# A gated cross-attention layer with a routed feed-forward on one core: the third results table given up, experts 4 and 5 sharing a tile, and the residual and expert 7 reordered at the end

**Profiler page.** How to read it: one execution, slowest core, us unless ns; L and a number is a source line. 1 busy time by engine, 2 the same in 40 slices (tenths; PEclk the granted TensorE clock), 3 DMA queues, 4 the chain that set the end, 5 groups by cost and what they waited for, 6 DMA issues and landing times.

```text
span 136.0 us, 2256 instructions
## 1 busy us (share of the span) xinstructions
PE 121.4 (89%) x694; PEld 83.7 (62%) x694; DVE 103.6 (76%) x268; ACT 74.3 (55%) x135; POOL 80.8 (59%) x134
## 2 busy tenths in 40 slices
PE   5998989899989999999998989999799999988910
PEld 2443845355545647653447747898599999975610
DVE  5599947757575655469999998796499999986952
ACT  4923676183454073708743798672697778811300
POOL 6769869999998442104088887860077667762000
PEclk9999999999999999999999999999999999999995
DMA  3999987002250000000049911113821011038325
GB/s 98 258 217 225 221 230 230 0 5 70 87 154 0 5 0 0 0 0 2 0 148 281 303 52 40 60 40 80 176 80 38 14 37 53 32 44 282 81 110 154
DMA packets 20282, 13.27 MB, mean 98 GB/s; under 512 B 3388, under 2 KB 17997, under 8 KB 20272
## 3 DMA queue, kind: packets, MB, share of 16 engines
q1 hardware_dynamic: 17984, 10.11, 30.1%
q0 software_dynamic: 1024, 1.86, 3.9%
q10 hardware_dynamic: 1264, 1.18, 2.6%
HBM read 7.78 MB, written 5.58 MB: 98 GB/s over the span
## 4 chain that ended last, share of the span: by engine, by line
PE 42%; DVE 16%; POOL 13%; DMA 13%; issue 10%; POOLq 1%; SPq 1%; ACT 1%; DVEq 0%
PE av L984 6%; PE turn L928 6%; PE sc L1253 5%; DVE top L1379 5%; POOL slots L588 5%; PE av L992 4%; DMA last_results<-p,result_of 4%; PE turn L941 3%; PE sc L1269 3%; DMA late<-last_results 3%; DMA X<-x 2%; PE turn L947 2%; DMA parts_all<-slots 2%; DMA slots<-rows,slot_of 2%; POOL shared L515 2%
## 5 line engine op out<-in xcount | busy, mean ns | idle before, releaser
L1379 DVE TENSOR_REDUCE top<-turn 128x3 fp32r<-128x462 f32 (+2 forms) x44 | 26.2, 606 | 13.6 <-PE turn L928 7.4
L731 ACT ACTIVATE p_all<-sc 128x1024 f32<-128x1024 f32 x16 | 15.5, 1022 | 16.5 <-PE sc L960 16.5
L928 PE MATMUL turn<-shared,q_all 128*128 128x462 f32 (+2 forms) x44 | 20.4, 468 | 2.4 <-DVE top L1379 0.8
L588 POOL DMA_INDIRECT slots<-rows,slot_of x16 | 17.6, 1100 | 8.2 <-issue 7.6
L637 POOL DMA_INDIRECT results<-p,result_of x13 | 14.6, 1124 | 13.0 <-DVE p L1668 8.6
L1253 PE MATMUL sc<-q_all,w_all 128*128 128x320 f32 x96 | 17.9, 323 | 0.0
L805 ACT ACTIVATE late<-sc,B 128x320 f32<-128x320 f32 x32 | 14.9, 522 | 2.1 <-PE sc L1253 2.0
L928 PEld LDWEIGHTS turn<-shared,q_all 128*128 128x128 f32 x44 | 8.3, 189 | 10.8 <-ACT q_pack_all L694 3.8
L1253 PEld LDWEIGHTS sc<-q_all,w_all 128*128 128x128 f32 x96 | 14.2, 188 | 1.1 <-DVE q_all L1658 0.6
L1685 DVE TENSOR_TENSOR shared<-late,shared 128x640 fp32r<-128x640 f32 x16 | 13.1, 822 | 0.3
L579 POOL TENSOR_SCALAR_AFFINE_SELECT p_all<-p_all 128x512 f32<-128x512 f32 x7 | 4.5, 637 | 7.8 <-ACT p_all L731 7.8
(11 more groups left out here) (257 smaller groups left out, 284.2 us busy)
## 6 DMA issues: line engine op xcount, KB each, us to landing
W<-w SPq DMA_DIRECT2D x8, 256.0 KB, 3.6
p_all<-w SPq DMA_DIRECT2D x8, 256.0 KB, 5.3
slots<-slot SPq DMA_DIRECT2D x1, 1386.0 KB, 10.8
results<-zeros SPq DMA_DIRECT2D x2, 512.0 KB, 9.5
parts_all<-slots SPq DMA_DIRECT2D x5, 198.0 KB, 2.9
X<-x SPq DMA_DIRECT2D x2, 256.0 KB, 3.5
last_results<-zeros SPq DMA_DIRECT2D x1, 512.0 KB, 6.2
xn_all<-results SPq DMA_DIRECT2D x2, 256.0 KB, 4.9
```

What stands on the lines that cost most here:

```text
L588: nc.gpsimd.indirect_dma_start(out=slots, out_offset=bass.IndirectOffsetOnAxis(ap=slot_of[:, c:c + 1], axis=0), in_=rows[:, t, :], in_offs ...
L731: act.activation(p0[:, t, heads, :], sc[:, heads, :], ACT.Exp, scale=SCALE).then_inc(sc_free, 1)
L928: mm = pe.matmul(o, qT[:, 0, b, qt * P:qt * P + P], kTr[:, b, h0:h0 + nh, 0:keys], start=True, stop=(qt >= 2), skip_group_check=True)
L1379: dve.tensor_reduce(top[:, qt, h0:h0 + nh, 3 * HD], ps[:, 0:nh * keys].rearrange("p (h k) -> p h k", h=nh), AX.X, ALU.max).then_inc(turn_f ...
```

**Starting point.**

| | us |
|---|---|
| median of 3 runs | 137.53 (137.47 to 139.25) |
| profiled execution | 137.86 |
| its span | 136.0 |
| busy in the span | PE 121.4, DVE 103.6, POOL 80.8, ACT 74.3 |

**Reference program.**

```
x = x + tanh(g_xattn) * attention(layernorm(x), ctx)
x = x + tanh(g_ffn)   * moe(layernorm(x))
```

```
onehot = one_hot(top2(softmax(xt @ Wr)), E)
rank   = cumsum(onehot, axis=0)
keep   = (rank <= capacity) * onehot
w      = einsum('tk,tke->te', topv, keep)
h      = gelu(einsum('td,edf->etf', xt, W1) + b1)
y      = einsum('etf,efd->etd', h, W2) + b2
out    = einsum('te,etd->td', w, y)
```

**Patch.**

1. `last_results` goes: its zeroing, its semaphores, its two loads, and its two additions of 512 columns. Expert 5 scatters into `results`. The four loads of `choice_rows` now wait for all scatters of experts 0 to 5.
2. `BEHIND` becomes (1, 3, 5, 7): expert 4 has two tiles, so POOL issues 15 scatters instead of 16, and PE turns one tile less for expert 4. Six small memsets of POOL and one waited step go.
3. The residual is added on PE: `add_residual(h)` multiplies `X` (512 columns, float32) with the identity into `sc`'s bank h, and `turn_sums` becomes four float32 matmuls with the identity that accumulate on it, instead of four transpositions. DVE adds the two choices to each other (two adds of 512 columns, the second with a step behind it) and then the bank to that (four of 256 as before).
4. PE: expert 5's results are turned after chunk 1 of `up(7)` instead of after chunk 2; the first half of `down(7)` is put ahead of `turn_results(6)`; the first matmuls of `pick_results(6)` are no longer ahead of `turn_results(7)`.
5. DVE: `results_out(5)` moves ahead of the second half of `split_hidden(6)`; `mark_tokens(6, 1)` moves from before expert 6's split to after `split_results(6)`; `mark_tokens(7, 0)` moves behind `split_results(7)`.
6. ACT: `add_bias(7)` comes ahead of the wait for the scatters.

The core of the diff:

```diff
-BEHIND = (1, 3, 7)
+BEHIND = (1, 3, 5, 7)
...
             for n in range(2):
-                sp.wait_ge(back[n], 16 * tiles_sent(STORED - n))
+                sp.wait_ge(back[n], 16 * tiles_sent(STORED + n))
             for h in range(2):
                 tiles = slice(QT * h, QT * h + QT)
                 sp.dma_start(choice_rows[:, 0, tiles], res_d[:, 0, tiles]).then_inc(choice_in[0][h], 16)
-            sp.wait_ge(h_split, 2 * E)
-            sp.wait_ge(last_back, 16 * ST)
-            sp.dma_start(last_rows[:, 0:QT], last_d[:, 0:QT]).then_inc(last_in[0], 16)
...
-                table, places, landed = (results, TOPK * T, back[e % 2]) if e < STORED - 1 else (last_results, T, last_back)
-                if e == STORED - 1:
-                    pool.wait_ge(last_laid, 16)
...
+            add_bias(E - 1)
             for n in range(2):
-                act.wait_ge(back[n], 16 * tiles_sent(STORED - n))
+                act.wait_ge(back[n], 16 * tiles_sent(STORED + n))
...
-            add_bias(E - 1)
             act.wait_ge(h_split, 2 * E)
-            act.wait_ge(last_back, 16 * ST)
-            act.dma_start(last_rows[:, QT:NT], last_d[:, QT:NT]).then_inc(last_in[1], 16)
...
-                    if finished is not None and c == FC - 2:
+                    if finished is not None and c == (1 if e == E - 1 else FC - 2):
                         turn_results(finished)
...
-                pe.wait_ge(h_ready, FC * E)
                 for n in range(QT):
-                    mm = pe.transpose(sc[:, h, n * P:n * P + P], sumT[:, h, n * P:n * P + P], identf[:, :])
+                    mm = pe.matmul(sc[:, h, n * P:n * P + P], sumT[:, h, n * P:n * P + P], identf[:, :], start=False,
+                                   stop=True, skip_group_check=True)
                 mm.then_inc(sum_turned, 1)
 
+            def add_residual(h):
+
+                pe.wait_ge(h_ready, FC * (E - 1) + h + 1)
+                pe.matmul(sc[:, h, :], identf[:, :], X[:, QT * h:QT * h + QT, :].rearrange("p n d -> p (n d)"),
+                          start=True, stop=False, skip_group_check=True)
+
+            down(E - 1, range(FC // 2))
             turn_results(E - 2)
-            down(E - 1)
-            pick_results(E - 2, 0, range(1))
+            down(E - 1, range(FC // 2, FC))
+            add_residual(0)
             turn_results(E - 1)
-            pick_results(E - 2, 0, range(1, tiles_of(E - 2)))
+            pick_results(E - 2, 0)
             pick_results(E - 2, 1)
+            add_residual(1)
...
                 for k in range(TOPK):
                     dve.wait_ge(choice_in[k][h], 16)
-                    step(dve.tensor_tensor(fin[:, tiles, :], fin[:, tiles, :], choice_rows[:, k, tiles], ALU.add))
+                last = dve.tensor_tensor(choice_rows[:, 0, tiles], choice_rows[:, 0, tiles], choice_rows[:, 1, tiles],
+                                         ALU.add)
+            step(last)
...
-                if at == 0:
-                    whole = slice(QT * h, QT * h + QT)
-                    dve.wait_ge(last_in[h], 16)
-                    step(dve.tensor_tensor(fin[:, whole, :], fin[:, whole, :], last_rows[:, whole], ALU.add))
                 dve.wait_ge(sum_turned, h + 1)
-                dve.tensor_tensor(fin[:, tiles, :], fin[:, tiles, :], sc[:, h, at * P:(at + n) * P].rearrange(
+                dve.tensor_tensor(fin[:, tiles, :], choice_rows[:, 0, tiles], sc[:, h, at * P:(at + n) * P].rearrange(
                     "p (n d) -> p n d", n=n), ALU.add).then_inc(fin_ready, 1)
```

More of the change, by code:

```diff
@@ L112, in build @@
         results = nc.dram_tensor("results", (TOPK * T, D), F32, kind="Internal").ap()
-        last_results = nc.dram_tensor("last_results", (T, D), F32, kind="Internal").ap()
         X = sb("X", [P, NT, D])
@@ L244, in build @@
         token_row = W1[:, :, :].rearrange("p n f -> p (n f)")
-        last_rows = late[:, 2 * QT * P:2 * QT * P + NT * D].rearrange("p (n d) -> p n d", n=NT)
         sumT = late[:, 0:2 * QT * P].rearrange("p (h q) -> p h q", h=2)
@@ L324, in build @@
         back = [sem(f"back{n}") for n in range(2)]
-        last_back, last_laid = sem("last_back"), sem("last_laid")
-        last_in = [sem(f"last_in{h}") for h in range(2)]
         token_ready, pick_ready, y_split = sem("token_ready"), sem("pick_ready"), sem("y_split")
@@ L335, in build @@
         res_d = results.rearrange("(g p n) d -> p g n d", g=TOPK, p=P)
-        last_d = last_results.rearrange("(p n) d -> p n d", p=P)
         NPIECES = 4
@@ L421, in _ @@
             for e in range(E):
-                if e == 2:
-                    sp.dma_start(last_d, zeros[:, :].unsqueeze(1).to_broadcast([P, NT, D])).then_inc(last_laid, 16)
                 if 2 <= e < SPLIT_FIRST:
@@ L604, in _ @@
                     step(pool.memset(table_row[:, :, 1:ST], float(T)))
[L605 to L614, removed]
+                    behind = slice(1, E, 2)
+                    pool.memset(chosen_first[0:LAST, behind, 0:1], 0.0)
+                    pool.memset(table_row[0:LAST, behind, 0:1], float(T))
+                    pool.memset(chosen_first[0:CAP - LAST, behind, 1:2], 1.0)
+                    pool.memset(table_row[0:CAP - LAST, behind, 1:2], 0.0)
+                    pool.memset(chosen_first[0:CAP - P, 0:E:2, 1:2], 1.0)
+                    step(pool.memset(table_row[0:CAP - P, 0:E:2, 1:2], 0.0))
                     pool.wait_ge(pool_step, steps[0])
@@ L637, in _ @@
                     nc.gpsimd.indirect_dma_start(
-                        out=table, out_offset=bass.IndirectOffsetOnAxis(ap=result_of[0:m, e, n:n + 1], axis=0),
+                        out=results, out_offset=bass.IndirectOffsetOnAxis(ap=result_of[0:m, e, n:n + 1], axis=0),
                         in_=y[0:m, e % 2, n, :], in_offset=None,
-                        bounds_check=places - 1, oob_is_err=False).then_inc(landed, 16)
+                        bounds_check=TOPK * T - 1, oob_is_err=False).then_inc(back[e % 2], 16)
         @block.scalar
@@ L1743, in _ @@
             mark_tokens(6, 0)
-            mark_tokens(6, 1)
-            split_hidden(6)
+            split_hidden(6, (0,))
             results_out(5)
+            split_hidden(6, (2,))
             split_hidden(7)
@@ L1749, in _ @@
             split_results(6)
-            mark_tokens(7, 0)
+            mark_tokens(6, 1)
             results_out(7)
             split_results(7)
+            mark_tokens(7, 0)
             mark_tokens(7, 1)
```

**Predicted.** Bound: two DMAs, then DVE's additions. Landing 2.6 and earlier scatter 1.2, less doubled load 1.8, plus 0.2 of DVE's row: -2.2 us; 137.86 becomes 135.66, median 0.33 below, 135.3 us (range 134.5 to 136.6).

**Effect.** Faster: a run takes 1.1% less time than it did.

| | before | after |
|---|---|---|
| median, us | 137.92 (137.47 to 139.25, 6 runs) | 136.44 (136.11 to 136.70, 6 runs) |
| profiled execution, us | 137.86 | 136.11 |
| its span, us | 136.0 | 133.9 |
| outside the span, us | 1.86 | 2.21 |

The ratio is 0.9886, 95% interval 0.9859 to 0.9913: about 1.5 us faster, which is within the 2%. (Medians are over all executions shown; the ratios leave out those that were over 1.5% slower than the fastest of the same kernel.) The forecast was 135.3 us and 2.2 us less than before; 136.44 lies in its range of 134.5 to 136.6, near the upper end. In the span the change is worth 2.1 us, so 0.35 us of that come back outside the span, and the rest of the difference is the spread of the runs.

The account below looks back on a forecast made before the run.

Parts of the forecast that it names:

- What bounds the kernel: a chain of two DMAs and DVE's additions: End of the kernel before: expert 5's last scatter, its table's load, then DVE's additions; PE's chain is 0.7 us shorter.
- the reading of the 4.97 us: Landing of expert 5's last scatter: slow because of the four loads of `results` beside it; undisturbed scatters take 2.3 us.
- Expert 5's results 0.95 us sooner: DVE's `results_out(5)`: runs from 116.95 to 117.5, where before it ended at 118.44.
- The pause of 0.79 us on POOL: POOL before expert 5's first scatter: pause of 0.79 us kept, so its three scatters start at 118.36, 119.63 and 120.90.
- Landing 2.4, second halves at 128.6: Expert 5's last scatter lands in 2.4 us, at 123.3; the second halves of the loads behind it land at 128.6.
- The stall of 0.3 in the middle of `down(6)`: PE in `down(6)`: wants expert 6's second half at 118.5, DVE has it at 118.7, so PE stalls 0.3 us.
- Residual 0.86 each, a turn 0.9 per half: PE near the end: each residual of 512 columns costs 0.86 us; each turn about 0.9, 1.1 to its end.
- The third mark eats the lead: DVE behind expert 7's results: a third mark, done at 126.55 against 126.43 before, eats the 0.6 us lead.
- The sum: the last addition at 131.4, -2.2 us: End of the kernel: last addition ends at 131.4 instead of 133.6, -2.2 us, giving a median of 135.3 us.
- The loads decide: Rival at the end: second halves land after 129.1, so DVE's row sets the end, 135.8 us; chance 0.24.
- Slower than before: Rival: the 4.97 us are the scatter's own at this place, not the loads' doing, 138.1 us; chance 0.06.
- Cheap turns: Rival at the end: a turn costs 0.66 us and the loads land at 128.2, 134.6 us; chance 0.16.

Follow-up runs that it names:

- held: The kernel before, with the four loads of `results` also waiting for expert 5's scatters and ACT's bias of expert 7 ahead of that wait: 139.07 us, ratio 1.0054.
- dve_residual: The changed kernel with the residual back on DVE and plain transpositions on PE: 136.69 us, ratio 0.9864.
- marks: The changed kernel with `mark_tokens(6, 1)` put into DVE's idle before `results_out(5)` and `mark_tokens(7, 0)` back before `results_out(7)`: 137.15 us, ratio 0.9947.
- pieces: The changed kernel with the turned sums and residual in four banks of 256 columns, a signal for each bank: 136.67 us, ratio 0.9881.
- no_share: The changed kernel, but experts 4 and 5 don't share a tile, so 16 scatters again: 136.16 us, ratio 0.9849.
- old_order: The changed kernel with the old order on PE and DVE: 137.38 us, ratio 0.9924.
- one_table: The kernel before with part 1 alone, and ACT's bias ahead of the wait: 137.65 us, ratio 0.9955.
- order_only: The kernel before with the new order on PE and DVE alone (parts 4 and 5): 137.62 us, ratio 0.9953.
- rep: The changed kernel run once more, unchanged (the repetition): 137.09 us against 138.06 for the kernel before, ratio 0.9933.
- memsets: The changed kernel, sharing kept, with POOL's six grouped memsets written as twelve smaller ones: 136.56 us, ratio 0.9884.
- both: The changed kernel with the edits of `marks` and `pieces` together: 136.91 us, ratio 0.9938.

**Why the prediction was right, point by point.**

- *What bounds the kernel: a chain of two DMAs and DVE's additions.* Right. `held` settles the reading of the 4.97 us, which I had from a comparison of rows 7 only.
- *Expert 5's results 0.95 us sooner.* Forecast 116.95 to 117.5, measured 116.84 to 117.40, 1.04 sooner than the 118.44 of before.
- *The pause of 0.79 us on POOL.* I kept it, and it went (0.31), which is 0.48 us in favour. Against it, expert 4's last scatter ended at 117.92 instead of 117.56, and expert 5's first took 1.27 us instead of 0.97. So the last one started only 0.17 us off, at 121.07. That is luck: three errors nearly cancelled.
- *Landing 2.4, second halves at 128.6.* 2.35 and 128.59 in the profile after. In other executions the second half was added 0.2 to 0.6 us later into the tail, so the value was at the good end of what occurs. The prediction's estimate of 4.4 us for the four loads was low: 5.17 us lie between the first issue and the addition of the second half.
- *The stall of 0.3 in the middle of `down(6)`.* The first six matmuls start at 117.52, so the next could have at 118.40; they started at 118.71. It is 0.3, or 0.6 when the cast is slow. `down(7)` gained less than the 0.7 us of the forecast: ACT starts its bias at 121.98 instead of 122.48.
- *Residual 0.86 each, a turn 0.9 per half.* 0.86 and 1.86 for both. Rows 9 were the right rows; four float32 matmuls with the identity take 0.93 us, where four transpositions were done in 0.66 to the end of the last. The residual itself hides in waits, as forecast: without it, in `dve_residual`, PE waits 0.62 us for ACT and 0.46 us for a mark in these places, and expert 7's results are multiplied from 10.00 us into the tail, against 10.02 in `marks`, which has the residual on PE and the same slow cast.
- *The third mark eats the lead.* Right in place: last mark 126.62 (forecast 126.55); `marks` shows a wait of 0.28 us for it.
- *The sum: the last addition at 131.4, -2.2 us.* 131.49 and -2.1 in the span. Its terms: landing 2.62 (forecast 2.6), earlier scatter 1.07 (1.2), doubled load 1.63 (1.8), DVE's row behind the load nothing (0.2). The mechanism held; the size in the median was 1.5 us. What was mis-sized is the step from the span to the median. I took the time outside the span (1.86) over unchanged, and it went to 2.21 in the profiled execution; and I put the median 0.33 us below the profiled execution, where it lay 0.33 us above it. These 0.35 and 0.66 us, with 0.1 in the span, are the 1.1 us by which 136.44 is above 135.3. I had set the change against the median of three runs, 137.53; with more runs that kernel's median was 137.92 to 138.5, and the profiled executions of the changed kernel were at the short end of its spans (133.9 of 133.9 to 134.3, 134.3 of 134.3 to 135.6). That 136.44 still falls in the range is partly luck: the upper end, 136.6, was put there for late loads, which are not what made the difference, and the repetition's 137.09 is beyond it.
- *The rivals.* "The loads decide" is what happened in `pieces`, `no_share` and `old_order` and nearly in the changed kernel itself. Of its price, +0.5, only `old_order` shows the like (+0.57, with other edits in it); in the other two the tail stayed the same within 0.1 us. "Slower than before" had the 4.97 us as its only leg, and it broke. "Cheap turns" never came: turns cost what float32 costs.

**What to carry to other kernels.**

A scatter whose landing is waited for is worth keeping apart from bulk loads if what must then be loaded behind it is small enough: here 2.6 us of landing paid for loading 1 MB instead of 512 KB behind it (0.94 us net in `one_table`), but not for 1.5 MB (`held`, 0.5 us longer). After such a gain look for what is late next before you polish it: here PE and the loads ended within 0.4 us of each other, so each single refinement (sharing a tile, earlier marks, finer signals) showed nothing. And compare a tail that starts after the noise, beside the medians, but look in it for what the edit didn't touch: the same scatter took 1.27 us in some of these traces and 1.55 in others, which is as much as most of the edits were worth.

**What the runs showed of the hardware that I had not expected.**

- The time outside the span moves by about 0.45 us with edits that don't touch the work: most executions lie near 1.8, near 2.2 or, as 7 of 12 of `marks`, near 2.7 us (`order_only` and the kernel before also have values from 1.9 to 2.1). Six memsets more on POOL took the changed kernel from 2.2 to 1.72.
- One and the same cast of 640 columns from SBUF to SBUF took 0.48 us in the profiles after, `rep`, `memsets` and `no_share` and 0.77 in `marks`, `pieces`, `both` and `dve_residual`. In the same four POOL's first scatter of expert 5 took 1.55 us and followed a pause of 0.47; in the others 1.27 to 1.33 and 0.30 or 0.31. The cast lies over the end of POOL's scatter before (116.97 to 117.94 in `marks`) and over the pause. The Trainium skill has a rule that fits: the page "SBUF — State Buffer", section "SBUF: two separate sides", says that GpSimd and a DVE operation that uses the second port hold a shared port pair exclusively, and that one blocks the other until it is done. The traces agree so far as both engines lose 0.3 us at this point in the same kernels; why the others escape, with the instructions at the same places of the tail, they don't tell, and no run took the contention away. Whether it goes by kernel or by execution is open too: only the changed kernel was profiled twice (1.27 both times).
- Twelve float32r matmuls of 512 columns with a new weight load each took 2.73 us without waits, 0.23 each; I had counted 0.213.
